# Attention scores of a decoder layer: one product of 64 by 128 weights becomes two of 64 by 64

## The chip, the cores and the metric

The kernel runs on one core of a Trainium2 chip. Its time is that of the device, in microseconds (us); of several executions the median counts. Beside the times there is one profiled execution, from which all rows below are taken. PE is TensorE's product, PEld its load of weights, DVE VectorE, ACT ScalarE, POOL GpSimd, SP SyncE.

## What is computed

One layer of a decoder on x of shape (2, 1024, 256) in fp32: causal self-attention with rotary positions, cross-attention to a context of 77 tokens, and a mixture of 64 experts of which each token uses four. Each adds its result to x after a layer norm.

```python
# self-attention, 16 heads of 64
q, k, v = split(layernorm(x) @ W_qkv); q, k = rope(q), rope(k)
dots = einsum('bhid,bhjd->bhij', q, k) * 64 ** -0.5          # causal mask, softmax over j
x = x + norm(relu(merge(softmax(dots) @ v) @ W_o1) @ W_o2) * gamma
# cross-attention, 16 heads of 16, 77 keys, with biases
scores = einsum('bhqd,bhkd->bhqk', Q, K) / sqrt(16)          # mask, softmax
x = x + merge(softmax(scores) @ V) @ Wo.T + bo
# experts
sel = sigmoid(layernorm(x) @ expert_sel.T); gates = the four largest of sel, else 0
x = x + sum over e of (relu(layernorm(x) @ keys[e]) * gates[:, e]) @ values[e]
```

The change touches the two products called dots and scores.

## The kernel before

The program writes one stream of instructions for each engine; semaphores order them. All operands of the attention are fp32; such a product goes through TensorE in two passes, each with its own load of weights and its own record.

Self-attention works on one sequence after the other, and in each on 8 pairs of heads. Three double pairs run in a hardware loop (`pairs`, L310), the last double pair is written out behind it. `body` (L696) writes TensorE's order for one pair by hand: between the scores of row tile k stand the transposes of earlier probabilities (L597), the values (L622) and the projection of the next pair (L536, L542), so that DVE and ACT have time for the softmax.

`scores` (L557) is called for k = 0 to 7, a tile of 128 query rows against (k + 1) x 128 key columns, in chunks of up to 512. q and k of a pair lie in `qk`, head hh on partitions 64 hh to 64 hh + 63. For each chunk and head one product has the 128 queries as weights (64 rows by 128 columns) and the keys as the moving operand; the two heads use the two row halves of the array and write to different PSUM banks of `sc`. In the chunk with the diagonal a bf16 product of 128 by 128 for each head then adds the causal mask (L578). The call waits, by k, for POOL and DVE to have written q and k (s_rot, s_first) and for ACT to have read the scores that stood in the bank (s_exp). DVE then takes the maximum of each row (L1388), ACT the exponential (L1045), TensorE transposes it.

`values` (L610) has weights of 128 rows by 64 columns, one column half of the array for each head. `head_out` (L822) of the cross-attention has weights of 77 rows by 32 columns in four column strips.

`head_scores` (L792) is the cross-attention's part: 32 calls, each for 128 queries and 8 heads. Two products, j = 0 and 1, with 64 rows of qT by 128 queries as weights and 308 columns of `kblk` (four heads of 77 keys each), then two bf16 products (L808) that add the mask.

`apart` (L306) increments the semaphore s_apart, for which nobody waits. A wait written before it is then held by this instruction of the engine's sequencer and not by the one behind. It stands so far on SP, POOL and DVE.

Of the kernel before, what the change touches and what calls it, by code (L numbers as in the profile page):

```python
# [27 lines left out]
P = 128  # L28
# [7 lines left out]
SK = 77  # L36
# [71 lines left out]
def build_program(nc, t):  # L108
    ctx = ExitStack()
    with ctx:  # L110
# [3 lines left out]
        def sb_in(c, name, shape, dt=F32):  # L114
            return c.enter_context(nc.sbuf_tensor(name, shape, dt))

        ps = [ctx.enter_context(nc.psum_tensor(f"bank{i}", [P, HALF], F32)) for i in range(4, 8)]
        sc = ctx.enter_context(nc.psum_tensor("scores", [P, 4, HALF], F32))
# [20 lines left out]
        qk = sb_in(m1, "qk", [P, 2, 2, SEQ])  # L139
# [74 lines left out]
        kblk = sb_in(m2, "kblk", [P, BATCH, KT, HEADS // 2, SK])  # L214
        qT = sb_in(m2, "qT", [P, 2, KT, HALF])
# [90 lines left out]
        def apart(eng):  # L306

            eng.sem_inc(s_apart, 1)
# [18 lines left out]
        def score_bank(k, hh, c):  # L327

            return 2 * hh + (k % 2 if k < 4 else c // HALF)
# [200 lines left out]
        def _(pe):  # L530
# [26 lines left out]
            def scores(PB, u, k, behind=True):  # L557

                if k in (0, 4):
                    if isinstance(PB, int) and PB == 0 and k == 0:  # L560
                        pe.wait_ge(s_rot, MOVES)
                    else:
                        pe.wait_ge(s_rot, PB * (4 * MOVES) - 2 * MOVES + MOVES * (2 if k == 0 else 4))
                    pe.wait_ge(s_first, 1 if k == 0 else 2)
                if k == 0 and behind:
                    pe.wait_ge(s_exp, PB * UNITS)
                elif k >= 2:
                    pe.wait_ge(s_exp, PB * UNITS + 2 * (k - (2 if k < 4 else 1)) + 2)
                for c in range(0, (k + 1) * P, HALF):
                    w = min(HALF, (k + 1) * P - c)  # L570
                    diag = c <= k * P < c + HALF
                    for hh in range(2):
                        rows = slice(64 * hh, 64 * (hh + 1))
                        last = pe.matmul(sc[:, score_bank(k, hh, c), 0:w], qk[rows, u, 0, k * P:(k + 1) * P], qk[rows, u, 1, c:c + w],  # L574
                                         start=True, stop=not diag)
                    if diag:
                        for hh in range(2):
                            last = pe.matmul(sc[:, score_bank(k, hh, c), w - P:w], ident_b[:], causal_b[:], start=False, stop=True)  # L578
                last.then_inc(s_s, 1)
# [115 lines left out]
            for b in range(BATCH):  # L695
                def body(PB, pair, pair2, u, use, nxt, nxt2, first):  # L696
                    seq = b + 1 if first else b
                    turn = nxt2 and isinstance(pair, int) and not first and b < BATCH - 1
                    scores(PB, u, 2)
                    transposes(PB, 0, 0)  # L700
                    transposes(PB, 0, 1)
                    scores(PB, u, 3)
                    transposes(PB, 1, 0)
                    transposes(PB, 1, 1)
                    if nxt:
                        proj(PB + 1, 1 - u, 0, seq)
                    transposes(PB, 3, 0)
                    transposes(PB, 2, 0)
                    scores(PB, u, 4)
                    transposes(PB, 2, 1)  # L710
                    if nxt:
# [80 lines left out]
            def head_scores(U):  # L792

                k, u = divmod(U, UX)
                i, m = u // 2, u % 2
                q0 = P * i
                if U >= 2:
                    pe.wait_ge(s_sub, U - 1)
                if u < 2:
                    pe.wait_ge(s_qd, KT * k + m + 1)  # L800
                    if U % (2 * UX) == 0:
                        pe.wait_ge(s_kvd, k // 2 + 1)
                for j in range(2):
                    rows = slice(64 * j, 64 * (j + 1))
                    pe.matmul(sc[:, 2 * m + j, 0:4 * SK], qT[rows, k % 2, m, q0:q0 + P],
                              kblk[rows, k // 2, m, 4 * j:4 * j + 4, :].rearrange("p h s -> p (h s)"), start=True, stop=False)
                for j in range(2):
                    last = pe.matmul(sc[:, 2 * m + j, 0:4 * SK], ident_b[:],  # L808
                                     mbias[:, k // 2, CHUNK * (k % 2) + i, :].unsqueeze(1).to_broadcast([P, 4, SK]),
                                     start=False, stop=True)  # L810
                last.then_inc(s_sx, 1)
# [90 lines left out]
            for slot in range(UNITS_X):  # L902
                back = slot - LAG
                if back >= 0:
                    probs_T(back, 0)
                head_scores(slot)
                if back >= 0:
                    probs_T(back, 1)
                if (k := chunk_at(slot, 2 * UX + 6)) is not None:
                    bases(k)  # L910
                if (k := chunk_at(slot, 2 * UX)) is not None:
                    ln2_T(k, [ob[:], pj[:]])
                if (k := chunk_at(slot, 2 * UX + 3)) is not None:
                    logits(k)
                for m in range(KT):
                    if (k := chunk_at(slot, UX + 1 + m)) is not None:
                        head_out(k, m)
                if (k := chunk_at(slot, -5)) is not None and k >= 1:
                    ln1_T(k, ps[2:4])
                if (k := chunk_at(slot, -4)) is not None and k >= 1:  # L920
                    queries(k)
                if slot == UX - 3:
                    keys_values(1, ob[:, 0:KT * SK], pj[0:SK, 0:DIM])
                if (k := chunk_at(slot, 2 * UX + 5)) is not None:
                    counts_and_ranks(k)
                if (k := chunk_at(slot, UX + 5)) is not None:
                    project(k)
# [1015 lines left out]
```

## Time and profile before

| | us |
|---|---|
| median of 3 runs | 1238.46 (1238.42 to 1238.96) |
| the profiled execution | 1239.61 |
| its span, first to last instruction | 1237.8 |
| PE busy | 1051.9 |
| DVE busy | 719.7 |
| ACT busy | 602.9 |
| POOL busy | 534.5 |

Self-attention fills the first 740 us or so, cross-attention and routing the time to about 960, the experts the rest. A busy time says how long an engine had at least one instruction in work; products overlap, so several records can share the same time. The chain is followed back from the last instruction to whatever released each step; what is not on it does not set the end. On the timeline, records of one line that follow each other are drawn together, and x says how many they are.

### The profile page before, as it was taken

How to read it: one execution, taken by the hardware profiler on the slowest of the kernel's cores; microseconds unless marked ns; L12 is line 12 of the kernel's file. 1: busy time of each engine (PE TensorE's matmuls, PEld its weight loads, DVE VectorE, ACT ScalarE, POOL GpSimd, SP SyncE). 2: the span in 40 equal slices, each digit the busy share in tenths (PEclk: the TensorE clock that was granted, in tenths of full speed). 3: DMA queues.
4: the chain of work that ended last, by engine and by line, in shares of the span. 5: the costliest groups of instructions: out<-in, count | busy, mean ns of one | idle time of the engine just before them, and what ended most of it. 6: DMA issues, size and time to landing. Idle time of an engine off the chain costs nothing.

```text
span 1237.8 us, 20393 instructions
## 1 busy us (share of the span) xinstructions
PE 1051.9 (85%) x6208; PEld 655.0 (53%) x6208; DVE 719.7 (58%) x1580; ACT 602.9 (49%) x1369; POOL 534.5 (43%) x470
## 2 busy tenths in 40 slices
PE   7899999997899799999999979788888727998930
PEld 4455555553564355555555544444455516887830
DVE  7755675657460667565765533565668734666638
ACT  1565655654461265565655661365655204665620
POOL 3544654454260066445644400002023675777750
PEclk9899999998999899999999989898989658999975
DMA  7011101110100220111030011060010575655427
GB/s 259 2 49 49 46 2 48 48 48 1 48 1 0 95 70 2 48 48 48 0 118 1 1 50 44 1 272 37 1 36 35 199 266 159 187 176 180 136 85 273
DMA packets 60931, 97.95 MB, mean 79 GB/s; under 512 B 9707, under 2 KB 51513, under 8 KB 60224
## 3 DMA queue, kind: packets, MB, share of 16 engines
q1 hardware_dynamic: 49344, 77.91, 19.0%
q0 software_dynamic: 9216, 17.08, 3.9%
q10 hardware_dynamic: 2304, 2.10, 0.5%
q8 instruction: 37, 0.61, 0.2%
q14 instruction: 30, 0.25, 0.1%
HBM read 75.80 MB, written 45.88 MB: 98 GB/s over the span
## 4 chain that ended last, share of the span: by engine, by line
PE 63%; DVE 16%; issue 7%; DMA 5%; POOL 5%; ACT 4%; DVEq 0%; POOLq 0%; SPq 0%; ACTq 0%
PE scores L574 12%; PE bank L622 10%; PE bank L597 8%; PE scores L758 4%; PE bank L542 4%; PE bank L536 4%; DMA yg<-ysb,dest 4%; DVE nmax L1388 3%; DVE x L1860 2%; POOL xs L501 2%; PE bank L819 2%; PE scores L578 2%; POOL yg L523 2%; PE scores L1020 2%; PE bank L838 2%
## 5 line engine op out<-in xcount | busy, mean ns | idle before, releaser
L462 POOL TENSOR_TENSOR qk<-t 32x512 f32<-32x512 f32 x248 | 315.6, 1272 | 353.9 <-DVE t L1382 312.2
L1053 ACT ACTIVATE pt<-bank 128x512 f32<-128x512 f32 (+3 forms) x320 | 148.4, 505 | 203.7 <-PE bank L597 203.3
L1388 DVE TENSOR_REDUCE nmax<-scores 128x1 f32<-128x128 f32 (+7 forms) x256 | 183.3, 753 | 101.3 <-PE scores L578 100.5
L1045 ACT ACTIVATE probs<-scores,nmax 128x128 f32<-128x128 f32 (+7 forms) x256 | 188.2, 743 | 74.7 <-DVE nmax L1388 72.2
L597 PE MATMUL bank<-ident,probs 128*128 128x128 f32 x1152 | 169.4, 280 | 17.8 <-DVE pt L1395 9.8
L574 PE MATMUL scores<-qk 64*128 64x512 f32 (+3 forms) x768 | 165.8, 538 | 19.5 <-ACT probs L1045 10.7
L597 PEld LDWEIGHTS bank<-ident,probs 128*128 128x128 f32 x1152 | 130.2, 143 | 60.9 <-issue 28.4
L523 POOL DMA_INDIRECT yg<-ysb,dest x128 | 126.1, 985 | 47.8 <-issue 25.3
L622 PE MATMUL bank<-pt,v 128*64 128x512 f32 (+3 forms) x768 | 130.9, 490 | 0.0
L536 PE MATMUL bank<-xT,wbuf 128*128 128x512 f32 x256 | 121.1, 597 | 1.7 <-DVE xT L1497 1.6
L574 PEld LDWEIGHTS scores<-qk 64*128 64x128 f32 x768 | 66.0, 193 | 74.0 <-issue 51.9
L622 PEld LDWEIGHTS bank<-pt,v 128*64 128x64 f32 x768 | 52.3, 137 | 75.3 <-issue 68.7
L1020 PE MATMUL scores<-vals,hT 128*128 x256 | 80.6, 397 | 9.3 <-DVE hT L1824 8.7
L501 POOL DMA_INDIRECT xs<-x,slots x64 | 62.1, 970 | 55.5 <-DVE slots L1683 37.0
L1316 ACT ACTIVATE ksel<-keys 128x256 f32 x128 | 53.3, 417 | 55.9 <-issue 43.7
L1010 PE MATMUL scores<-xgT,ksel 128*128 128x128 f32 x512 | 79.1, 277 | 0.0
L1408 DVE TENSOR_TENSOR oT<-bank,inv_b 128x512 f32 (+1 forms) x32 | 22.0, 687 | 97.4 <-PE bank L622 97.4
L1846 DVE COPY ysb<-scores 128x256 f32<-128x256 f32 x128 | 54.1, 423 | 39.1 <-DMA yg<-ysb,dest 23.2
L819 PE MATMUL bank<-ident,sx 128*77 128x128 f32 x256 | 45.7, 307 | 30.8 <-ACT ptx L1185 29.0
L1380 DVE TENSOR_TENSOR t<-bank,cos_t 128x512 f32<-128x512 f32 x64 | 43.9, 686 | 47.3 <-PE bank L536 47.2
L1002 PE MATMUL bank<-ident,x 128*128 128x128 f32 x256 | 49.5, 276 | 22.9 <-DMA x<-xs 22.9
L1010 PEld LDWEIGHTS scores<-xgT,ksel 128*128 128x128 f32 x512 | 68.2, 194 | 0.4 <-ACT xgT L1321 0.4
(244 smaller groups left out, 1470.0 us busy)
## 6 DMA issues: line engine op xcount, KB each, us to landing
xs<-in_blank SPq DMA_DIRECT2D x16, 1056.0 KB, 7.6
x<-xs SPq DMA_DIRECT2D x128, 132.0 KB
vals<-yg SPq DMA_DIRECT2D x16, 512.0 KB, 10.4
wbuf<-in_wqkv SPq DMA_DIRECT2D x16, 384.0 KB, 3.2
xb<-in_x SPq DMA_DIRECT2D x2, 1024.0 KB, 7.4
x<-xb SPq DMA_DIRECT2D x2, 1024.0 KB, 4.5
yg<-ysb,dest POOLq DMA_INDIRECT x128, 2.4
out<-x ACTq DMA_DIRECT2D x16, 128.0 KB, 4.7
```

Source lines behind the costliest of these rows:

```text
L462: pool.tensor_tensor(qk[at:at + 32, u, PARTS[j] // 2, cols], t1[rows, j % 2], t2[rows, j % 2], ALU.add).then_inc(s_rot, 1)
L501: pool.indirect_dma_start(t["xs"], bass.IndirectOffsetOnAxis(ap=slots[:, c:c + 1], axis=0), x3[:, CHUNK * (k % XBUF) + i, :], None).then_i ...
L523: pool.indirect_dma_start(t["yg"], bass.IndirectOffsetOnAxis(ap=dest[:, s:s + 1], axis=0), ysb[:, s % RING, :], None, bounds_check=ASSIGNE ...
L536: last = pe.matmul(bank, wbuf[:, u, k, which * P:(which + 1) * P], xT[:, seq, k, HALF * half:HALF * (half + 1)], start=k == 0, stop=k == K ...
L574: last = pe.matmul(sc[:, score_bank(k, hh, c), 0:w], qk[rows, u, 0, k * P:(k + 1) * P], qk[rows, u, 1, c:c + w], start=True, stop=not diag)
L597: last = pe.transpose(tb[idx % 2][:, P * i:P * (i + 1)], probs[:, (2 * k + hh) % PROBS, (c + i) * P:(c + i + 1) * P], ident[:])
L622: last = pe.matmul(ob[DH * hh:DH * (hh + 1), q0:HALF], v[:, u, kt, DH * hh:DH * (hh + 1)], (pt if g else pt0)[:, hh, kt, q0:HALF], start=k ...
L1010: last = pe.matmul(sc[:, s % 2, 0:P], ksel[:, s % 4, HID * k:HID * (k + 1)], xgT[:, s % 2, P * k:P * (k + 1)], start=k == 0, stop=k == KT - 1)
L1020: pe.matmul(sc[:, 2 + s % 2, 0:DIM], hT[:, s % 2, :], vals[:, bass.ds(e, 1), :].rearrange("p o d -> p (o d)"), start=True, stop=True).then ...
L1045: act.activation(probs[:, n % PROBS, 0:(k + 1) * P], scores_of(k, hh), ACT.Exp, bias=nmax[:, n:n + 1], accum_out=rs[:, n:n + 1]).then_inc( ...
L1053: act.activation(turned(k, hh, c, n), turned_bank(idx, n), ACT.Copy).then_inc(s_ev["act"], 1)
L1388: dve.tensor_reduce(nmax[:, n:n + 1], scores_of(k, hh), axis=AX, op=ALU.max, negate=True).then_inc(s_mx, 1)
```

## The change

Each scores product is split by its weights: two products of 64 rows by 64 columns, m (or n) = 0 and 1, take the place of one of 64 by 128. They take queries 0 to 63 and 64 to 127 of the tile, have the same moving operand as before, and write PSUM partitions 0 to 63 and 64 to 127 of the same bank. With the two heads, or j, four products for each chunk use the four quarters of the array. The self-attention's call also gets an `apart(pe)` behind its waits; the mask products are as before.

```diff
--- before.py
+++ after.py
@@ -566,13 +566,15 @@
                     pe.wait_ge(s_exp, PB * UNITS)
                 elif k >= 2:
                     pe.wait_ge(s_exp, PB * UNITS + 2 * (k - (2 if k < 4 else 1)) + 2)
+                apart(pe)
                 for c in range(0, (k + 1) * P, HALF):
                     w = min(HALF, (k + 1) * P - c)
                     diag = c <= k * P < c + HALF
                     for hh in range(2):
                         rows = slice(64 * hh, 64 * (hh + 1))
-                        last = pe.matmul(sc[:, score_bank(k, hh, c), 0:w], qk[rows, u, 0, k * P:(k + 1) * P], qk[rows, u, 1, c:c + w],
-                                         start=True, stop=not diag)
+                        for m in range(2):
+                            last = pe.matmul(sc[64 * m:64 * (m + 1), score_bank(k, hh, c), 0:w], qk[rows, u, 0, k * P + 64 * m:k * P + 64 * (m + 1)],
+                                             qk[rows, u, 1, c:c + w], start=True, stop=not diag)
                     if diag:
                         for hh in range(2):
                             last = pe.matmul(sc[:, score_bank(k, hh, c), w - P:w], ident_b[:], causal_b[:], start=False, stop=True)
@@ -802,8 +804,9 @@
                         pe.wait_ge(s_kvd, k // 2 + 1)
                 for j in range(2):
                     rows = slice(64 * j, 64 * (j + 1))
-                    pe.matmul(sc[:, 2 * m + j, 0:4 * SK], qT[rows, k % 2, m, q0:q0 + P],
-                              kblk[rows, k // 2, m, 4 * j:4 * j + 4, :].rearrange("p h s -> p (h s)"), start=True, stop=False)
+                    for n in range(2):
+                        pe.matmul(sc[64 * n:64 * (n + 1), 2 * m + j, 0:4 * SK], qT[rows, k % 2, m, q0 + 64 * n:q0 + 64 * (n + 1)],
+                                  kblk[rows, k // 2, m, 4 * j:4 * j + 4, :].rearrange("p h s -> p (h s)"), start=True, stop=False)
                 for j in range(2):
                     last = pe.matmul(sc[:, 2 * m + j, 0:4 * SK], ident_b[:],
                                      mbias[:, k // 2, CHUNK * (k % 2) + i, :].unsqueeze(1).to_broadcast([P, 4, SK]),
```

## Rows read from the trace of the kernel before

**Rows 1.** The page, busy time of each engine (us, share of span, instructions).

```profile
PE 1051.9 (85%) x6208; PEld 655.0 (53%) x6208; DVE 719.7 (58%) x1580; ACT 602.9 (49%) x1369; POOL 534.5 (43%) x470
```

**Rows 2.** The page, the chain that ended last, shares of the span by line.

```profile
PE scores L574 12%; PE bank L622 10%; PE bank L597 8%; PE scores L758 4%; PE bank L542 4%; PE bank L536 4%; DMA yg<-ysb,dest 4%; DVE nmax L1388 3%; DVE x L1860 2%; POOL xs L501 2%; PE bank L819 2%; PE scores L578 2%; POOL yg L523 2%; PE scores L1020 2%; PE bank L838 2%
```

**Rows 3.** Busy us, 190 to 230: PE, PEld, DVE, ACT, POOL; then the clock.

```profile
190.00:230.00 40.00, 39.06 (x242) 22.76 (x241) 24.23 (x39) 23.41 (x56) 21.12 (x17) 1.00 0.12 37
```

**Rows 4.** The chain in time, 485 to 512: start us, us, what.

```profile
489.87 1.92 PE scores L574 x8
...
498.27 0.42 PE scores L574 x4
...
508.11 1.06 PE scores L574 x4
```

**Rows 5.** Timeline, TensorE, one self-attention call: start us, us, engine, line.

```profile
312.86 0.70 PE L574 MATMUL scores<-qk 64*128 64x512 f32 x2
...
313.82 0.60 PE L574 MATMUL scores<-qk 64*128 64x512 f32 x2
```

**Rows 6.** Timeline, TensorE, values.

```profile
332.41 0.65 PE L622 MATMUL bank<-pt,v 128*64 128x512 f32 x2
...
332.89 0.60 PE L622 MATMUL bank<-pt,v 128*64 128x512 f32 x2
```

**Rows 7.** Timeline, TensorE, cross-attention outputs, short windows.

```profile
828.77 0.64 PE L838 MATMUL bank<-ptx,vz 77*32 77x512 f32 x4
...
828.79 1.05 PE L838 MATMUL bank<-ptx,vz 77*32 77x512 f32 x5
```

**Rows 8.** Timeline, TensorE, the next 16 records of that line.

```profile
830.51 1.90 PE L838 MATMUL bank<-ptx,onez 77*32 77x512 f32 x16
```

**Rows 9.** Weight loads by shape: busy us, mean ns, idle us before.

```profile
L622 PEld LDWEIGHTS bank<-pt,v 128*64 128x64 f32 x768 | 52.3, 137 | 75.3 <-issue 68.7 <-ACT pt L1053 0.3
```

**Rows 10.** Two sequencer lines: duration ns min/median/max, first and last start.

```profile
L308 DVEq EVENT_SEMAPHORE  x1: 21/21/21, 7.9 to 7.9; - x1
...
L585 PEldq EVENT_SEMAPHORE  x80: 51/51/51, 49.5 to 739.1; - x80
```

**Rows 11.** Timeline, DVE, from 7.7.

```profile
7.78 1.63 DVE L1492 TENSOR_SCALAR xn<-xn,mv,rstd 128x256 f32<-128x256 f32 x4 [0.15 <-DVE rstd L1490]
```

**Rows 12.** Timeline about two transposes of the sums.

```profile
45.80 1.28 DVE L1401 COPY rinv<-rsi 128x512 f32<-128x512 f32 x1
...
47.13 0.20 PEld L606 LDWEIGHTS bank<-ident,rinv 128*128 128x128 f32 x2 [0.82 <-DVE rinv L1401]
...
85.92 1.19 DVE L1401 COPY rinv<-rsi 128x512 f32<-128x512 f32 x1
...
87.23 0.20 PEld L606 LDWEIGHTS bank<-ident,rinv 128*128 128x128 f32 x2 [0.79 <-issue]
```

**Rows 13.** Waits of TensorE, whole span: us in total, times, longest us.

```profile
PE scores L574 <- ACT probs L1045: 10.7, 2, 8.9
...
PE bank L606 <- DVE rinv L1401: 7.9, 12, 1.5
PE scores L574 <- DVE xb L1603: 7.7, 1, 7.7
```

**Rows 14.** The chain in time, cross-attention scores, first and last of 18.

```profile
789.43 0.72 PE scores L805 x4
...
947.70 0.72 PE scores L805 x4
```

**Rows 15.** Timeline, TensorE, last two transposes before a scores call.

```profile
329.28 0.38 PE L597 MATMUL bank<-ident,probs 128*128 128x128 f32 x2
...
329.59 0.19 PEld L574 LDWEIGHTS scores<-qk 64*128 64x128 f32 x2 [0.17 <-issue]
```

**Rows 16.** The mask products: one call on the timeline, and their group.

```profile
309.10 0.29 PE L578 MATMUL scores<-causal_b,ident_b 128*128 128x128 bf16 x2
...
L578 PE MATMUL scores<-causal_b,ident_b 128*128 128x128 bf16 x256 | 37.1, 227 | 0.0
```

## Prediction, made before the changed kernel was run

> **What bounds the kernel now.** I read the page's busy times first, then the chain of work that ended last, then stretches of the self-attention with their granted clock, then single products on the timeline.
>
> The page gives TensorE 1051.9 us busy of 1237.8, the other engines half or less [rows 1]. In the chain the largest entry is the scores line, L574, with 12% [rows 2]. In one stretch of 40 us from the middle of self-attention TensorE is busy for 39.06 us at full clock, DVE for 24.23, ACT for 23.41, POOL for 21.12 [rows 3]. So in this stage a shorter TensorE instruction shortens the kernel, as long as nobody else becomes late; the others have 16 us of 40 to spare.
>
> How one call of the scores is spent is what this change is about. On the chain, the calls with 128 and 512 key columns take 0.42 and 1.06 us, and the one with 1024 columns 1.92 [rows 4]. From 512 to 1024 columns it is 0.86 us more: an fp32 product is two passes (the two products of such a call stand as x4 records), so a pass of 512 columns is 0.43 us, and 128 more columns cost 0.21. Both heads of a pair run beside each other in it, otherwise it would be twice that. What is left in each call is 0.42 - 0.21 = 0.21 us that does not depend on the columns: the first weight load, which nothing hides since the array has just come from another shape, and the way out to the next shape. Only that part can get smaller, because the columns that stream through stay the same: each of the four new products still has all its key columns, only half of the query columns as weights.
>
> **The change, part by part.** (1) *Four products in place of two.* Do four run beside each other? Scores now: two records start together, 0.70 us long in the first pass of a call, 0.60 in a later one [rows 5]. Values, whose weights are 64 columns wide, two beside each other: 0.65 and 0.60 [rows 6]. The cross-attention outputs, four strips of 32 columns: four records start together, in 0.64 us all four have ended, and the last of them has started 0.02 after the first (828.79 against 828.77) [rows 7]; and 16 records of 512 columns are through when the next 16 start after 830.51 - 828.77 = 1.74 us [rows 7, 8], which is four passes of 0.43. Four products beside each other therefore cost no more stream than two. What no row shows is two row halves and two column halves at the same time; the bounds are "as four strips do" (no extra time) and "column halves one after the other" (each pass twice, the rival priced below). I take the first: the pair of row halves and the four column strips are each shown at full overlap.
>
> (2) *The first weight load of a call* is 64 columns in place of 128. Such a load takes 137 ns where it exists now, on the values [rows 9]; what a call waits for its first load is the excess of its first pass: 0.70 - 0.60 = 0.10 us now [rows 5], 0.65 - 0.60 = 0.05 with 64 columns [rows 6]. Saved: 0.05 us per call. Loads of the later passes lie beneath the pass before: nothing saved there.
>
> (3) *Four starts in place of two.* Four starts take 0.02 us from first to last [rows 7], which is under 0.01 a step and so under 0.01 for two. The way out waits for the last: 0.01 lost. Net of (2) and (3): 0.04 us per call, between 0 (stagger and way out eat it) and 0.05.
>
> (4) *apart(pe)*: an increment of a semaphore that nobody waits for, once per call, self-attention alone. It takes the wait that stood on the first weight load onto an instruction of TensorE's sequencer. No increment of that kind stands on PE before; on DVE it is 21 ns, and a plain wait of that kind on PE 51 [rows 10]. The DVE increment at 7.9 us is carried out while four TENSOR_SCALARs run from 7.78 to 9.41 in one piece, so it does not empty that engine [rows 10, 11]. On PE the sequencer runs ahead of the array while this is busy, so I cost it at nothing except where the wait is what ends last. Then there is a price, and the transposes of the sums show it: where the load holds the wait itself, it starts at 47.13 after rinv is ready at 45.80 + 1.28 = 47.08; where a sequencer instruction of L604 holds it (the load's idle time is then put down to issue), at 87.23 after 85.92 + 1.19 = 87.11 [rows 12]. That is 0.12 against 0.05: 0.07 us. Calls of the scores that TensorE really stands still for are four: two for an exp, one for xb [rows 13], and the very first for qk; none in the steady pairs. Some 4 x 0.07 = 0.3 us.
>
> (5) *Cross-attention*: 32 calls of the same form, 308 columns wide. The same 0.04 each, without the increment. But DVE and ACT share that stage's chain: scores stand on it 18 times, from 789.43 to 947.70 [rows 14].
>
> (6) *Sequencer and code*: 768 + 128 pairs of load and product more. The next part of the rivals prices it; in the forecast it is zero, under 0.43 us passes.
>
> The sum: the eight calls of a pair take 0.42 + 0.63 + 0.84 + 1.06 + 1.28 + 1.49 + 1.70 + 1.92 = 9.34 us (those not in rows 4 by 0.21 for each 128 columns), times 16 pairs 149.4; the chain holds 12% of 1237.8 = 148 on L574 [rows 2], so practically all 128 calls are on the path. 128 x 0.04 = 5.1, cross 18 x 0.04 = 0.7, late waits -0.3: 5.5 us less. The profiled execution took 1239.61 us with a span of 1237.8; the median of three is 1238.46, so it stands 1.2 above. Forecast: 1238.5 - 5.5 = 1233.0. With the bounds of (3), 146 x 0.05 = 7.3 at most and nothing at least.
>
> **Rivals.** *The increment is paid on TensorE* (the slower side). The mechanism: per call of the self scores the sequencer is not ahead, or the increment waits for the products before it. The last transposes before a call end at 329.28 + 0.38 = 329.66, while the scores' load starts at 329.59 [rows 15]: 0.07 us of overlap would be lost, and 0.07 for the restart behind a sequencer instruction [rows 12]. Restart alone: 128 x 0.07 = 9.0, less 5.5, is +3.5 us: 1242. Both: 128 x 0.14 = 17.9, +12.4: 1251. It decides from 0.04 us per call on. For it: no PE row shows this instruction. Against it: the DVE row, and 51 ns waits on the sequencer that stand among back-to-back transposes.
>
> *Issue becomes the bound in the short calls.* The two bf16 products of L578 are 0.29 us together at a mean of 0.227 [rows 16], so they start 0.06 apart, the closest steady spacing of pairs of load and product that must follow each other. Eight such pairs in a 128-column call are 0.5 us against 0.21 of stream: +0.3 less the 0.04; in the 256-column call 0.5 against 0.43: +0.07; from 384 on the stream is longer. Per pair of heads +0.37 - 8 x 0.04 = +0.05, times 16 about +1 us: 1239. Against it: starts within a group lie under 0.01 apart [rows 7], out of a queue filled ahead. The Trainium skill, "TensorE: Matmul & The Clock Gate", section on the 2.5 ns above the ideal gap, states some 62 ns per MATMUL in the sequencer where hardware decode is off, which would be this rival with nearly the same number; with decode on it states a floor of about 25 ns, which would leave the forecast as it is. No row here tells which holds for a burst of eight.
>
> *The saving is given back.* TensorE waits in nearly each pair up to 0.6 us for rinv or the copy ahead of its transpose [rows 13]. If these waits hang on DVE and ACT work that starts no earlier, some calls' saving is lost; with more than half lost it is -2 us: 1236.5. Against it: that work starts from scores, too.
>
> *Column halves do not overlap.* Then the change doesn't do what it says: each pass twice. Per pair of heads 4608 key columns, 9 x 0.86 = 7.7 us, times 16 = 124, and the cross calls 18 x 0.51 = 9: +133 - 5 = 1366. Rows 7 speak against it.
>
> **How the numbers follow.** Forecast 0.62; increment paid 0.11; issue 0.12; given back 0.11; no overlap 0.04. A measurement of this kernel tells from no change what is over 0.2%, 2.5 us. Faster: 0.62, less a little where the per-call gain is near its lower bound, plus the milder form of given back: 0.64. Same: issue, given back, the least gain: 0.23. Slower: increment and no overlap, less the increment's mildest form: 0.13. The forecast's own range is 1231.0 to 1236; with issue and given back it reaches 1240, which leaves out the increment in its dearer form and the missing overlap.
>
> **What the profile after would show.** The steps are right if, at full clock, calls of L574 take 0.38, 0.59, 0.80, 1.02 and 1.88 us on the chain, four MATMUL records start together, the load is near 137 ns, and a 512-column pass still starts every 0.43. The increment shows as a load that starts more than 0.20 us after the last transpose has started, or after that transpose has ended. Issue shows as 128-column calls longer than 0.42. No overlap shows as passes of 0.43 with two records each, and calls near 3.6 us. I am wrong if calls shorten by 0.04 and the time does not, since then the path is not what the chain says.

## The result and the profile after

| | before | after |
|---|---|---|
| median | 1238.44 us (4 runs, 1237.10 to 1238.96) | 1226.86 us (4 runs, 1225.83 to 1230.03) |
| ratio | | 0.9912, 95% interval 0.9892 to 0.9933 |
| span of the profiled execution | 1237.8 us | 1224.0 us |

The change saves 11 us; forecast were 5.5, at most 7.3. Run again later, in five more executions, it gave 0.9915 (0.9902 to 0.9927). The lines of the page that answer to [rows 1, 2], the stretch that answers to [rows 3], and the calls that answer to [rows 4], all of the kernel after:

```profile
PE 1035.4 (85%) x7104; PEld 629.3 (51%) x7104; DVE 723.8 (59%) x1580; ACT 602.9 (49%) x1369; POOL 534.4 (44%) x470
...
PE scores L576 11%; PE bank L624 10%; PE bank L599 8%; PE bank L542 5%; PE scores L760 5%; PE bank L536 4%; DVE nmax L1391 3%; DMA yg<-ysb,dest 3%; PE scores L1023 2%; DVE x L1863 2%; POOL xs L501 2%; POOL yg L523 2%; PE scores L1013 2%; PE scores L580 2%; PE bank L822 2%
...
190.00:230.00 40.00, 39.01 (x294) 21.86 (x293) 24.45 (x38) 23.56 (x57) 21.12 (x17) 1.00 0.12 38
```

The chain in time (start us, us, what), one pair:

```profile
484.99 1.88 PE scores L576 x16
...
493.35 0.38 PE scores L576 x8
...
494.83 0.59 PE scores L576 x8
...
501.82 0.81 PE scores L576 x8
...
503.07 1.02 PE scores L576 x8
```

Forecast were 0.38, 0.59, 0.80, 1.02 and 1.88: all agree to 0.01 us. The timeline of single products (against [rows 5]), the weight load by shape (against [rows 9]) and the new instruction of the sequencer (against [rows 10]) say why:

```profile
308.08 0.66 PE L576 MATMUL scores<-qk 64*64 64x512 f32 x4
...
308.56 0.61 PE L576 MATMUL scores<-qk 64*64 64x512 f32 x4
...
L576 PEld LDWEIGHTS scores<-qk 64*64 64x64 f32 x1536 | 46.9, 134 | 77.2 <-issue 77.1
...
L308 PEldq EVENT_SEMAPHORE  x128: 51/51/51, 24.9 to 722.0; - x128
```

Four records start together in the first pass, 0.66 us from the first start to the last end where two took 0.70, and 0.61 for the next group of four: the first pass is 0.05 longer than a later one, where it was 0.10. The load takes 134 ns. A pair of heads in the loop takes 40.11 us before and 39.84 after, read from the first projection product of two pairs that follow each other (starts of L536, timeline of before, then of after):

```profile
200.35 0.59 PE L536 MATMUL bank<-xT,wbuf 128*128 128x512 f32 x1
...
240.46 0.59 PE L536 MATMUL bank<-xT,wbuf 128*128 128x512 f32 x1
```

```profile
199.93 0.59 PE L536 MATMUL bank<-xT,wbuf 128*128 128x512 f32 x1
...
239.77 0.59 PE L536 MATMUL bank<-xT,wbuf 128*128 128x512 f32 x1
```

So 0.27 us a pair are saved, where the forecast had eight times 0.04, 0.32. All eight calls of a pair stand on the chain 0.04 shorter; where the missing 0.05 goes no row says. Times 16 this is 4.3 us, 0.8 under the forecast for self-attention. On the chain, 14 of the 18 entries of cross-attention's scores take 0.68 us where 15 of 18 took 0.72, the forecast 0.04 again. It is not where the 11 us come from; the profiled span fell by 13.8.

**Where the rest is.** I compared the two traces at the same places of the program: the start of the hidden layer of the second sequence, the first cross-attention score, and the product that makes the map of the experts. The rows are from the views of one line; the last two numbers ahead of the shape are first and last start. Before:

```profile
L758 PEld LDWEIGHTS scores<-oT,wo x64: 186/190/192, 747.7 to 783.9; 128*128 128x128 f32 x64
...
L805 PEld LDWEIGHTS scores<-kblk,qT x128: 182/186/334, 789.4 to 950.7; 64*128 64x128 f32 x128
...
L995 PEld LDWEIGHTS scores<-owner,iota_ee x2: 284/307/330, 1005.2 to 1005.4; 64*128 64x128 f32 x2
```

After:

```profile
L760 PEld LDWEIGHTS scores<-oT,wo x64: 186/190/192, 739.0 to 775.2; 128*128 128x128 f32 x64
...
L808 PEld LDWEIGHTS scores<-kblk,qT x256: 129/132/228, 780.6 to 940.4; 64*64 64x64 f32 x128
...
L998 PEld LDWEIGHTS scores<-owner,iota_ee x2: 282/306/330, 990.9 to 991.0; 64*128 64x128 f32 x2
```

Up to the hidden layer 8.7 us are gained (747.7 to 739.0), up to the map 14.3 (1005.2 to 990.9); behind it nothing more. A part of such a difference belongs to the single execution. Before reaches the first product for the last pair (L536) at 670.3 us; three later traces whose program is that of before up to there, but for an increment in one (experiments 3, 4 and 7), reach it at 667.8, 668.3 and 672.7. The stretch from that product to the hidden layer repeats much better, and is used below. The windows over the edge behind the last pair and over the routing show what differs: the granted clock. Columns are stretch, length, busy us of PE, PEld, DVE, ACT and POOL, granted clock, DMA share, GB/s. Before:

```profile
711.00:748.00 37.00, 28.68 (x163) 16.24 (x164) 12.09 (x19) 20.33 (x41) 0.00 (x0) 0.91 0.25 78
728.60:731.80 3.20, 3.20 (x10) 1.20 (x9) 0.00 (x0) 0.79 (x2) 0.00 (x0) 0.50 0.00 0
735.40:738.60 3.20, 2.90 (x14) 2.53 (x13) 0.67 (x3) 2.34 (x5) 0.00 (x0) 0.50 0.23 18
951.00:1005.00 54.00, 34.77 (x256) 23.59 (x252) 39.40 (x150) 17.81 (x33) 31.09 (x32) 0.65 0.55 213
961.00:977.50 16.50, 15.72 (x96) 10.19 (x95) 10.97 (x32) 3.41 (x6) 12.51 (x14) 0.50 0.31 109
```

After, at the same places of the program:

```profile
702.00:739.00 37.00, 27.21 (x212) 14.30 (x210) 14.05 (x22) 22.06 (x47) 0.00 (x0) 1.00 0.23 78
941.00:991.00 50.00, 29.36 (x257) 21.58 (x253) 39.29 (x149) 17.71 (x33) 31.29 (x33) 0.75 0.59 231
```

Before, TensorE's granted clock is 0.50, which is 1.2 GHz, twice in that edge and for 16.5 us in the routing; after, it is 1.00 (2.4 GHz) all through the edge, and the mean of the routing rises from 0.65 to 0.75. The question for the experiments: do the four-quarter products hold the clock up, do shorter calls remove waits, or does the clock only fall elsewhere because everything has moved?

### The profile page after: what moved, and what is told of

Read it like the earlier page. It is cut to its first block, busy times and chain, and to the rows that moved or that the text cites. A ratio compares the mean times of both kernels' runs of the same rounds, so it can differ in the third digit from the quotient of the medians.

```text
span 1224.0 us, 22312 instructions
## 1 busy us (share of the span) xinstructions
PE 1035.4 (85%) x7104; PEld 629.3 (51%) x7104; DVE 723.8 (59%) x1580; ACT 602.9 (49%) x1369; POOL 534.4 (44%) x470
## 4 chain that ended last, share of the span: by engine, by line
PE 63%; DVE 16%; issue 7%; POOL 5%; ACT 5%; DMA 4%; DVEq 0%; POOLq 0%; ACTq 0%; SPq 0%
PE scores L576 11%; PE bank L624 10%; PE bank L599 8%; PE bank L542 5%; PE scores L760 5%; PE bank L536 4%; DVE nmax L1391 3%; DMA yg<-ysb,dest 3%; PE scores L1023 2%; DVE x L1863 2%; POOL xs L501 2%; POOL yg L523 2%; PE scores L1013 2%; PE scores L580 2%; PE bank L822 2%
## 5 line engine op out<-in xcount | busy, mean ns | idle before, releaser
L576 PE MATMUL scores<-qk 64*64 64x512 f32 (+3 forms) x1536 | 156.8, 509 | 19.9 <-ACT probs L1048 10.9
L599 PEld LDWEIGHTS bank<-ident,probs 128*128 128x128 f32 x1152 | 128.9, 142 | 60.3 <-issue 28.9
L536 PE MATMUL bank<-xT,wbuf 128*128 128x512 f32 x256 | 120.5, 594 | 0.9 <-DVE xT L1500 0.8
L576 PEld LDWEIGHTS scores<-qk 64*64 64x64 f32 x1536 | 46.9, 134 | 77.2 <-issue 77.1
L1319 ACT ACTIVATE ksel<-keys 128x256 f32 x128 | 53.3, 417 | 54.6 <-issue 54.4
```

Source lines behind the costliest of these rows:

```text
L536: last = pe.matmul(bank, wbuf[:, u, k, which * P:(which + 1) * P], xT[:, seq, k, HALF * half:HALF * (half + 1)], start=k == 0, stop=k == K ...
L576: last = pe.matmul(sc[64 * m:64 * (m + 1), score_bank(k, hh, c), 0:w], qk[rows, u, 0, k * P + 64 * m:k * P + 64 * (m + 1)], qk[rows, u, 1, ...
L599: last = pe.transpose(tb[idx % 2][:, P * i:P * (i + 1)], probs[:, (2 * k + hh) % PROBS, (c + i) * P:(c + i + 1) * P], ident[:])
```

## Experiments

Every figure is against runs of the kernel before on the same chip; the ratio's distance from 1 is given in us of 1238.

**1. The change again.**

> The changed kernel once more. Its steady pairs are 0.285 us shorter than before each (4.6 us in 16), which is the forecast; 7 to 8 us more of the profiled gain lie in stretches where the granted clock differs between the two traces. Clock theory: the saved time outside the calls comes and goes with the time at the lower clock, so the executions spread over some 4 us (1226 to 1230) and a second profile has its lower-clock stretches elsewhere; span against mean clock lies on one line. Wait theory: the saving outside the calls comes from waits of PE that shorter calls remove, and the second profile shows the same steps stage by stage, within 0.5 us.

Measured: 1226.46 us (1225.22 to 1231.71), -10.5 us. The trace's own execution is one of the long ones (span 1229.9). Its steady pairs are the same, its edge behind the last pair is at full clock again and its routing is short again; but in cross-attention it has a low stretch that the first trace has not, and loses there 4.8 us. The span follows the mean clock: 1229.9 and 1227.9 at 0.928, 1224.6 at 0.931, 1223.4 and 1223.6 at 0.935. The full clock behind the last pair and the shorter routing reproduce, the clock in cross-attention does not: neither theory is whole.

**2 and 3. Each half of the change alone.**

```diff
# self only: cross-attention's products as before
-                    for n in range(2):
-                        pe.matmul(sc[64 * n:64 * (n + 1), 2 * m + j, 0:4 * SK], ...)
+                    pe.matmul(sc[:, 2 * m + j, 0:4 * SK], qT[rows, k % 2, m, q0:q0 + P], ...)
# cross only: the kernel before with the hunk at L805 alone
```

> Only self-attention is split (with the apart), cross-attention scores as before. By the calls alone: 128 x 0.04 = -5 us, 1233.5. Clock theory: -5 plus or minus 4, not tied to the cross edit. Wait theory: all of the gain ahead of 790 us stays, 8.7 us at the first cross-attention product, total about -10.

> Only cross-attention is split. By the calls alone: -0.7 to -1.3 us, 1237.5. Clock theory: that, plus or minus 3 from lower-clock stretches behind 790 us. Wait theory: -5, since the profiled kernel after gains 5.6 us more between 790 and 1005 us, where only this edit works.

Measured: self only 1232.69 us (1230.33 to 1235.70), ratio 0.9967 (0.9954 to 0.9980), -4.1. Cross only 1233.83 us (1231.50 to 1237.93), 0.9973 (0.9963 to 0.9984), -3.3. The halves sum to 7.4 us, the whole gives 10.5. The same three places as above, read in each trace (us), and the granted clock behind the last pair:

| kernel | hidden layer starts | edge behind last pair | first to last cross score | last cross score to map |
|---|---|---|---|---|
| before | 747.7 | 0.91 | 161.3 | 54.5 |
| self only | 738.7 | 1.00 | 161.4 | 54.5 |
| cross only | 745.2 | 0.91 | 161.1 | 49.2 |
| both (first trace) | 739.0 | 1.00 | 159.8 | 50.5 |
| both (experiment 1) | 740.9 | 1.00 | 164.6 | 49.2 |

The edge goes with the self-attention half, the routing with the cross-attention half. Each half does something to the clock behind its own stage, besides its calls: either the products do it, or the time at which they end.

**4. The increment alone.** `+ apart(pe)` in `scores`, nothing else.

> The kernel before with the increment on PE in each self-attention call and nothing else. Forecast of the increment: +0.3 us, no change. Clock theory: no change on the mean, but the spread of the executions may grow to 3 us. A third theory, that the increment itself makes the kernel faster (it takes the wait off the weight load, which can then be dispatched early): -4 us or more.

Measured: 1237.89 us (1237.02 to 1239.80), ratio 1.0007 (0.9999 to 1.0016), +0.9. The increment costs nothing that can be told from no change; the third theory, that it makes the kernel faster, falls. Its trace has the edge and the routing at the same clock as before, 0.91 and 0.65:

```profile
709.00:746.00 37.00, 28.70 (x163) 16.27 (x164) 12.06 (x19) 20.31 (x41) 0.00 (x0) 0.91 0.24 78
949.30:1003.20 53.90, 34.50 (x255) 23.58 (x253) 39.46 (x149) 17.47 (x32) 31.21 (x33) 0.65 0.55 215
```

**5 and 6. Late at the last but one pair.** In both, products that nobody reads are put ahead of the first transposes of that pair, in a bank that these then fill:

```diff
+            def fill(bank, n):
+                for _ in range(n):
+                    pe.matmul(bank, ident_b[:], causal_b[:].unsqueeze(1).to_broadcast([P, 4, P]), start=True, stop=True)
...
                     reuse(PB, idx)
+                    fill(tb[idx % 2][:], ahead)     # ahead = 11 on the kernel before, 5 on the kernel after
```

> The kernel before, with eleven bf16 products of 512 columns that nobody reads (2.4 us) ahead of the first transposes of the last but one pair of the second sequence. In all three traces without split self scores the granted clock falls to 1.2 GHz twice in the edge behind the last pair (at about 728 and 735 us), in all three with them never; the split ones get there 2.3 us of 8 shortened pairs earlier, with respect to the moments at which the clock has changed before. The 2.4 us put the unsplit kernel where the split ones lie. Clock-timing theory: the two low stretches go, and the 2.4 us are given back: total within 1 us of before (1237). Theory that the four-quarter products themselves hold the clock up: the low stretches stay, total +2.4, 1239.6.

> The changed kernel with five such products (1.1 us) in the same place, which put it where the unsplit kernel lies. Clock-timing theory: the low stretches at the edge behind the last pair come back, total +1.1 + 2.5 = +3.6 us, about 1230. Theory of the products themselves: +1.1, 1227.5.

Measured: before with 2.4 us, 1239.77 us (1237.73 to 1241.02), ratio 1.0018 (1.0008 to 1.0029), +2.2. The low stretches stay (edge at 0.86); by its letter this speaks for the products. But its trace shows something else as well: from the last cross score to the map of the experts it takes 50.5 us, in place of the 54.5 of before. So the low stretch of the routing is gone in a kernel without any split product, with a delay some 290 us ahead of it; it is one trace, and whether the delay did it or the single execution is open. After with 1.1 us, 1231.95 us (1227.18 to 1232.40), ratio 0.9943 (0.9920 to 0.9966): 3.5 us less gain than the 0.9915 of the change itself, for 1.1 us of work. The two intervals touch, the runs are from different chips, and the five executions fall apart into 1227.2 and 1228.2 (clock 0.933 and 0.935) and three near 1232 (0.927 and 0.928), so the medians alone prove little. The trace does: the low stretches of the edge are back, with split products running in them; that speaks against the products:

```profile
704.70:741.70 37.00, 28.16 (x194) 14.73 (x194) 12.50 (x20) 20.49 (x41) 0.00 (x0) 0.91 0.23 78
```

Both can be true of one mechanism if the first delay was the wrong size. Experiment 8 takes that up.

**7. Late in the routing.**

```diff
             pe.wait_ge(s_res, LAST)
+            fill(ps[2][:], 8)
             for m in range(KT):
                 last_heads(0, m)
```

> The kernel before, with eight such products (1.7 us) behind the last cross-attention scores, ahead of the outputs of the last heads. Before, self only and apart only all have 17 us at 1.2 GHz some 9 us behind the last cross scores and then need 53.8 us to the map of the experts; the three with split cross scores don't have it and need 48.5 to 49.8. Clock-timing theory: the delay moves the following waits and the 17 us stretch goes; 5 us less 1.7: -3, 1234. Theory that the split products themselves hold the clock up, or that the routing is sped up by anything else of the split: +1.7, 1239.

Measured: 1232.53 us (1231.28 to 1233.99), ratio 0.9962 (0.9951 to 0.9973), -4.7 for 1.8 us more work (the eight products stand from 950.01 to 951.84), with the old scores. From the last cross score to the map of the experts it takes 49.2 us, as the kernels with split cross scores do (49.2 to 50.5), in place of 54.5. Two rows of its timeline and the window over its routing:

```profile
955.42 0.66 PE L824 MATMUL bank<-ident,sx 128*77 128x128 f32 x4
956.95 0.63 PE L824 MATMUL bank<-ident,sx 128*77 128x128 f32 x4 [0.86 <-ACT ptx L1191]
...
949.00:997.50 48.50, 28.70 (x261) 19.89 (x261) 39.19 (x149) 17.32 (x32) 31.35 (x33) 0.79 0.60 234
```

The delay lies in a wait that was there anyway: the transposes behind it wait 0.86 us where they waited 2.58 in the kernel before (there: "956.06 0.66", then "959.30 0.63 ... [2.58 <-ACT ptx L1185]"). What it changes is that TensorE has work in a part of that wait, and the low stretch that began at 961 us in before is gone. So the 5 us of the routing are the clock's and need no split product. Whether the filled idle time or the shift does it, this run doesn't tell. Nor is the whole -4.7 a measure of the routing: its trace also takes 157.0 us from the first to the last cross score, 4.3 less than before, in a part that lies ahead of the added work: the low stretch from 837 to 848 us is not in this execution.

**8. The right size of delay.** `ahead = 5` on the kernel before.

> As the first late-tail kernel (the kernel before with unread products at the last but one pair), but with five of them, 1.1 us, in place of eleven. The busy times of TensorE in its edge behind the last pair, taken from the trace of before and moved by a delay, leave the waits least bunched for delays of about 0.5 to 1.6 us and bunched again from 1.9 on, which is where the 2.4 us lay. Clock-timing theory: the two low stretches at 728 and 735 us go, which gives back 2.1 us: total -1.0, 1236.4, in spite of 1.1 us more work. Otherwise: +1.1, 1238.6.

Measured: ten executions in two groups of five, 1229.3 to 1230.8 us (mean clock 0.935 to 0.937) and 1237.3 to 1239.3 (0.927 to 0.928); median 1234.07, which lies in neither, ratio 0.9962 (0.9940 to 0.9984). The trace is of the upper group (1237.35) and has the edge at full clock:

```profile
708.00:745.00 37.00, 27.16 (x173) 15.03 (x172) 13.71 (x22) 21.85 (x47) 0.00 (x0) 1.00 0.23 78
```

There the hidden layer of the second sequence starts at 744.7 us, 1.0 earlier than in the trace of the increment alone (745.7), although 1.1 us of work came in: as forecast. What the lower group has in addition can't be said, since none of it was traced.

The edge by itself, from the first product for the last pair (L536) to the hidden layer (us). The work added in experiments 5, 6 and 8 lies ahead of it, that of experiment 7 behind it:

| trace | L536 starts | hidden layer starts | between |
|---|---|---|---|
| before | 670.3 | 747.7 | 77.4 |
| cross only | 667.8 | 745.2 | 77.4 |
| increment alone | 668.3 | 745.7 | 77.4 |
| before, 1.1 us late (experiment 8) | 669.4 | 744.7 | 75.3 |
| before, 2.4 us late (experiment 5) | 671.7 | 750.4 | 78.7 |
| before, late in the routing (experiment 7) | 672.7 | 749.6 | 76.9 |
| both (first trace) | 664.1 | 739.0 | 74.9 |
| both (experiment 1) | 666.0 | 740.9 | 74.9 |
| self only | 663.8 | 738.7 | 74.9 |
| both, 1.1 us late (experiment 6) | 664.7 | 741.7 | 77.0 |

Without split products the edge takes 77.4 us with the two low stretches and 75.3 without them, with split products 77.0 and 74.9. The clock is worth 2.1 us there, either way, and the shorter calls 0.4. Each delay has one trace only, and the edge is not quite fixed without one: experiment 7's, which is the kernel before up to there, has one of the two low stretches and takes 76.9.

**9 to 12. Waits filled in both kernels.** The first filling, and what the second adds:

```diff
# first: behind the first two scores of the first sequence, ahead of the second sequence, behind the last cross scores
+                    pe.wait_ge(s_v, 2); fill(ob[:], 36)
+                    fill(sc[:, 0, :], 30)
+            fill(sc[:, 0, :], 9)                   # between the two transposes
# second: in cross-attention, and ahead of the experts
+                fill_narrow({2: 14, 10: 8, 16: 15, 24: 15}.get(slot, 0))   # ident_b[:, 0:32] into tb[0][96:128, :]
+            fill(ps[2][:], 85)
```

> The kernel before with products that nobody reads in three waits of TensorE that are ahead of a low stretch: 36 at the first pair (wait of 8.9 us), 30 ahead of the second sequence (7.7 us), 9 between the two transposes behind the last cross scores (2.6 us). If the low stretches come from these waits, they go at 29 to 39, 418 to 428 and 961 to 978 us, and what ran in them at 1.2 GHz gets shorter: 4 + 3 + 4 us, 1226. If the clock is not what costs there (DVE and ACT being the bound), no change.

> The changed kernel with the unread products in three waits, as in the filled kernel before (1224.0). Calls alone: 4.6 us of the pairs and 1 us of cross-attention less: 1218.5. If the extra gain of the change was the clock's, the filled pair differs by that and not by 11; if it belongs to the split, the filled pair also differs by 11: 1213.

> The kernel before, filled in three waits as above, and also in four waits of cross-attention (after scores 2, 10, 16, 24, with products of 32 columns) and in the wait ahead of the experts (85 products). If the fills hold the clock, the low stretches at 797 to 807, 838 to 848, 872 and 913 us and the last one ahead of the experts' first tiles go: 2 to 6 us below 1224. If products of 32 columns don't count for the clock, the four stretches stay and only the experts' start gains, 1 to 2 us.

> The changed kernel with all these fills. Calls alone: 5.6 us below the same fills on the kernel before, whatever that is. If the extra gain belongs to the split: 10 us below it.

| kernel | median us | range | ratio (95%) |
|---|---|---|---|
| before, first filling | 1224.04 | 1222.06 to 1232.75 | 0.9904 (0.9875 to 0.9933) |
| after, first filling | 1223.92 | 1223.61 to 1226.59 | 0.9889 (0.9869 to 0.9909) |
| before, second filling | 1218.99 | 1216.09 to 1221.54 | 0.9849 (0.9829 to 0.9870) |
| after, second filling | 1214.10 | 1213.30 to 1215.29 | 0.9802 (0.9784 to 0.9820) |

The clock was what cost in these waits: the kernel before, filled three times, is level with the split one (0.9904 against its 0.9912 and 0.9915, all within each other's intervals), and filled more often it is 8 us faster (0.9849). The window 28.9 to 39 us, before and then with the first filling (its trace is of a long execution, 1229.94):

```profile
28.90:39.00 10.10, 3.67 (x12) 1.43 (x12) 7.31 (x11) 3.16 (x14) 3.81 (x3) 0.50 0.13 40
```

```profile
28.90:39.00 10.10, 8.96 (x46) 4.06 (x45) 8.31 (x12) 3.40 (x14) 4.25 (x3) 1.00 0.20 65
```

With the second filling, run side by side on one chip, the split is worth 4.9 us by the medians and 5.8 by the ratios, against 5.6 forecast from the calls and 10 if the whole gain were its own. Each has four executions, whose times don't overlap, and the same mean clock (0.959 to 0.966 and 0.959 to 0.965); from the two intervals the difference is uncertain by some 3 us, so 10 is out, but not by far. The two traces, of the shortest execution of the one and the second longest of the other, differ by 1.4 us only. With the first filling it is worth 1.9 by the ratios, on two chips and with intervals that overlap, below the forecast: there the unsplit kernel had the better clock (0.947 to 0.950 in its four short executions, against 0.938 to 0.941). The split with the second filling is the best kernel of the study, 24 us below before. The slices of granted clock, in tenths, from the pages of before and of that kernel:

```profile
PEclk9899999998999899999999989898989658999975
```

```profile
PEclk9999999998899999999999999999999879999975
```

The slices of cross-attention (26 to 31, counted from 1) stand at 898989 in the first line and at 999999 in the second, with unread products of 32 columns in its waits; with the first filling, which leaves cross-attention alone, the page of the split kernel has 998889 there.

## Why the prediction was wrong

1. *What bounds the kernel*, *four products beside each other*, *the first weight load*, *four starts*: right, each to 0.01 us, and the net 0.04 us a call with them. Of the pair's 0.32 us 0.27 came.
2. *The increment* was costed at nothing and +0.3 us; measured +0.9 us, with an interval from -0.1 to +2.0. Its rival, 9 to 18 us for the increment by itself, is out: +2.0 would be under 0.02 us a call.
3. *Issue in the short calls* is out: the 128-column call is 0.38 us with its eight pairs of load and product, 0.05 each. The Trainium skill ("TensorE: Matmul & The Clock Gate", section on the gap above the ideal 53.3 ns) gives some 62 ns per MATMUL with hardware decode off, and a floor of about 25 ns with either way of decoding. The first would make this call 0.5 us, which the trace doesn't show; its 0.05 a pair lies above the floor.
4. *The saving is given back*: 0.05 of 0.32 us a pair at most, against more than half. Its support was read loosely, too: the longest wait for rinv in [rows 13] is 1.5 us and not 0.6, which holds for the steady pairs, and the wait for the copy is not among those rows.
5. *The sum* is what failed. It took the time outside the changed calls as fixed. I had read the granted clock of one steady stretch, 1.00 [rows 3], and no clock of the edges and of the routing, though the page's clock line showed slices of 0.5 to 0.9 there. A kernel with 186 us at 1.2 GHz out of 1237.8 (mean clock 0.925, so 2 x 0.075 x 1237.8) has a second term: what the low stretches cost when waits move. In the first pair of traces that time fell by 19 us (0.932 after). The sum had this term at nothing without a reason; what it was worth is the 11 us measured less some 5 of the calls, 6 us. The forecast needed a term of that size and of either sign.

What the runs showed in place of that step: the granted clock falls behind some of TensorE's waits and not behind others, and which ones it are changes when the work around them moves by 1 or 2 us. Shown by experiments: 1.1 us of work brings the low stretches back into the split kernel's edge (experiment 6, one trace), and the same work takes them out of the unsplit one's (8, one trace), 2.1 us each; work in a wait takes 5 us out of the routing without any split (7); and with many waits filled the split is worth about 5 us (11, 12). Attribution of the 11 us: about 5 are the shorter calls, 4.3 of them measured in the pairs and 0.7 on the chain of cross-attention. The rest lies behind the last pair and in the routing. Behind the last pair: 2.1, by the table under experiment 8. In the routing: 54.5 to 49.2 or 50.5, so 4 to 5. Part of this the clock takes back in cross-attention in some executions, 4.8 us between the two traces of the changed kernel. In this list only the calls are the change's own work; the two other entries were had without it, by 1.1 and 1.8 us of unread products. Not shown: why the halves fall 3 us short of the whole, why self only saves 4.1 us where its calls and the edge make 6.4, and what decides behind which waits the clock falls. The place of the low stretches may depend on both halves; no run was made for that.

The delay of 2.4 us missed its aim: the edge behind it took 1.3 us more than before, not 2 less, while the routing, at which it was not aimed, took 4 us less in its trace. I had matched the start of the pair and not the waits behind it; the delay of 1.1 us, in the same place, cleared the edge. That reason is argued and was found afterwards; what is measured is that 1.1 us clears the edge and 2.4 us doesn't.

## What to carry to other kernels

Read the granted clock for each stage before a sum is made, and where a stage has stretches at 1.2 GHz behind waits of TensorE, forecast a change of the times around it with a second term of either sign. A gain that is larger than its mechanism should be taken apart with a delay: if added work in the same place gives the same gain, that part is not the change's own. And look at all executions and not at the median alone, since they can fall into two groups by their clock. Filling long waits of TensorE with products that nobody reads was worth 19 us here, more than the change; splitting a product of 64 rows by 128 weight columns over the quarters of the array was worth 0.04 us for each call, and nothing for the stream.

## What was not expected of the hardware

The same 1.1 us of products ahead of the last but one pair made one of two almost equal kernels 3.5 us slower and the other 4.7 faster by the medians, and moved the edge behind it by +2.1 and -2.1 us in the traces. Some stages also repeat closely with their low stretches left in: the traces of before, self only and increment alone take 215.8, 215.9 and 215.9 us from the first cross score to the map of the experts, although they reach that score at 789.4, 780.4 and 787.3 us; those with split cross scores take 210.3, 210.3 and 213.8. The trace of experiment 8, with the same stretch in its routing, takes 216.8, so it is no rule, and no run tests what is behind it. The Trainium skill, "TensorE: Matmul & The Clock Gate", section on HAM oscillation, has waits that throw the clock down. The traces agree: behind the wait of 8.9 us at the first pair the clock is 0.50, and with that wait filled 1.00. They add that a shift of 1.1 us decides whether it falls in the edge.
